# Multiplications without a reader behind the quads of three graph streams

## The chip, the cores and the metric

The kernel runs on one core of a Trainium2 chip. The metric is the device time of one launch in microseconds; lower is better. The median of three runs before the change is 6000.23 us.

The core has five engines that run side by side and wait for each other by semaphores: TensorE multiplies matrices (PE in the profile, PEld its loading of weights), VectorE (DVE) and ScalarE (ACT) work on elements, GpSimd (POOL) issues the gathers here, SyncE (SP) the other transfers. Each engine takes its own instructions in order.

## The reference, cut to what matters

A two-layer graph transformer on 6,250 nodes of 256 features with 106,250 edges, sorted by target. Each layer adds a graph attention and a linear attention to the residual, then a feed-forward by experts. The graph attentions are what the change touches:

```
h = x @ W                                   # per node and head
e = leaky_relu(a_src[src] + a_dst[dst])     # per edge
e_max = segment_max(e, dst)
alpha = exp(e - e_max[dst]) / segment_sum(...)
out = segment_sum(alpha * h[src], dst)      # per target node
```

There are three of them: one with 8 heads in layer 0, one with 4 heads and one with 1 head in layer 1.

## The kernel before

Each graph attention is a stream (stream 0, 1 and 2 here; L0, L1, L2 in the code). The edges lie in 464 slots of two units of 128 edges, where all edges of a slot belong to one block of 128 target nodes. A stream has NG2 = 58 rounds of 16 units. Round k prepares the weights of its own 16 units, and in the same pass through the loop the units of the round before, g = k - 1, are multiplied. The five engines each have a function of the stream, with one loop over the rounds.

GpSimd (`stream_gpsimd`, L955) gathers the source rows of one unit per indirect DMA into a ring of 48 units. From the 49th unit on it waits, every second unit, until TensorE has multiplied the slot that held that place (slot_mm). SyncE (`stream_sync`) fetches masks and relative targets and counts a round's rows as there when its 16 gathers have landed (L945, rows_there).

VectorE (`stream_vector`) computes the scores of round k (L989 to L994, which wait for rows_there), finds running maxima along the edges (`runs`, L1001 and L1003), carries them over the units on one row (`carry`, L1011 to L1027), forms the difference to the maximum (`reference`, L1033 to L1037), multiplies the gathered rows by their weights in four parts (`weigh`, L1046, m_ready), rescales a running sum (L1055) and adds each slot's product to its block (`add`, L1068, slot_added).

ScalarE (`stream_scalar`) copies the turned scores (L1244), writes one-hot matrices for the quads (L1227, L1230) and for the target terms (L1238, L1240), and takes the exponential (L1250) and the weights (L1252, L1253).

TensorE (`stream_tensor`) has in one pass, in this order: `turn` (L1151, the scores of round k transposed), quad 0 of round g, `edges` (L1155, L1156), quad 1, `cols` (L1161), quad 2, `expand` (L1143, sixteen small products for round k + 1), `back` (L1167, L1168), quad 3. A quad (L1180) is two slots of two f32 multiplications, each slot into one of three PSUM banks in turn; it waits for the one-hot matrices (s_ready), the weighted rows (m_ready) and, per slot, until VectorE has added the slot three before (slot_added), whose bank it takes:

```
if n >= 3:
    e.wait_ge(slot_added, n - 2)
for i in range(2):
    t = e.matmul(banks[n % 3][:, 0:YW], Sr[...], GV[...], ...)
t.then_inc(slot_mm, 1)
```

Streams 0 and 2 run alone (`Alone`). Beside stream 1 the linear attention's output stage is done (`Out1`), one block of 128 nodes per round in the first 51 rounds: its steps hang between the stream's own, on TensorE L1911 behind quad 0, L1919 behind the edges, L1927 behind quad 1, L1939 behind the columns, L1948 behind quad 2 and L1959 behind `back`. `ident` is the 128x128 identity in f32, NREL a table of 128x1024 f32 in SBUF.

Of the kernel before, what the change touches and what calls it, by code (L numbers as in the profile page):

```python
# [16 lines left out]
NB = 49  # L17
# [4 lines left out]
NS = NT + 48  # L22
# [97 lines left out]
def program(nc, A, out):  # L120
    ctx = ExitStack()
    with ctx:
        def sb(name, shape, dt=F32):
            return ctx.enter_context(nc.sbuf_tensor(name, shape, dt))

        def sem(name):
            return ctx.enter_context(nc.semaphore(name))
# [18 lines left out]
        ident = sb("ident", [128, 128])  # L146
# [5 lines left out]
        NREL = sb("NREL", [128, 2 * NSP])  # L152
# [9 lines left out]
        banks = [ctx.enter_context(nc.psum_tensor(f"ps{i}", [128, 512], F32)) for i in range(8)]  # L162
# [694 lines left out]
        def mix0_gpsimd(e):  # L857
# [24 lines left out]
        r_ready, s_ready, m_ready, slot_mm, slot_added, y_clear, den_ready, split_ready, scaled = [  # L882
            sem(n) for n in ("r_ready", "s_ready", "m_ready", "slot_mm", "slot_added", "y_clear", "den_ready", "split_ready", "scaled")]
# [18 lines left out]
        class Alone:  # L902


            def after_scores(self, e, r):
                pass

# [6 lines left out]
        def g_of(L):  # L914
            return Gflat[:, 0:48 * L.YW].rearrange("p (u n) -> p u n", n=L.YW)
# [214 lines left out]
        def stream_tensor(e, L, walk, side):  # L1130
            H, P, YW = L.H, L.P, L.YW
            GV = g_of(L)

            def expand(k, v):
                K = L.k0 + k
                if v == 0 and K:
                    e.wait_ge(e_ready, K)
                e.wait_ge(oh_ready, 2 * K + v + 1)
                for s in range(8 * k + 4 * v, 8 * k + 4 * v + 4):
                    at = bass.ds(walk.to(s, L.TS, WORDS), 3 * H)  # L1140
                    for i in range(2):
                        u = 2 * (s - 8 * k) + i
                        t = e.matmul(BK_AD[:, 3 * H * u:3 * H * u + 3 * H], OHr[v][:, 128 * (u % 8):128 * (u % 8) + 128], AD3[:, at], start=True, stop=True)  # L1143
                t.then_inc(ad_ps, 1)

            def turn(k):
                K = L.k0 + k
                if K:
                    e.wait_ge(x_ready, K)
                e.wait_ge(e_ready, K + 1)  # L1150
                e.transpose(BK_T[0:P, 0:128], AD[:, 0:P], ident[:, :]).then_inc(t_ps, 1)  # L1151

            def edges(k):
                e.wait_ge(run_ready, L.k0 + k + 1)
                e.transpose(BK_T[0:1, 128:128 + P], B2[0:P, 0:1], ident[0:P, 0:P])  # L1155
                e.transpose(BK_T[0:1, 256:256 + P], B2[0:P, 127:128], ident[0:P, 0:P]).then_inc(edge_ps, 1)  # L1156

            def cols(k):
                e.wait_ge(row_ready, L.k0 + k + 1)
                for i in range(2):  # L1160
                    t = e.matmul(BK_T[0:P, 384 + i:385 + i], ROW[0:1, i, 0:P], ones[0:1, 0:1], start=True, stop=True)  # L1161
                t.then_inc(col_ps, 1)

            def back(k):
                e.wait_ge(ex_ready, L.k0 + k + 1)
                w = BK_W[(L.k0 + k) % 2]
                e.transpose(w[:, 0:P], B2[0:P, :], ident[0:P, 0:P])  # L1167
                e.matmul(w[:, 128:128 + H], OHROW[0:1, :], DD[0:1, 0:H], start=True, stop=True).then_inc(al_ps, 1)  # L1168

            def quad(g, q):  # L1170
                Q = 4 * (L.k0 + g) + q
                e.wait_ge(s_ready, Q + 1)
                e.wait_ge(m_ready, Q + 1)
                for s in range(8 * g + 2 * q, 8 * g + 2 * q + 2):
                    n = L.s0 + s
# [3 lines that stand above are left out]
                        u = 2 * s + i  # L1179
                        t = e.matmul(banks[n % 3][:, 0:YW], Sr[:, u % 8, :], GV[:, u % 48, :], start=(i == 0), stop=(i == 1))  # L1180
                    t.then_inc(slot_mm, 1)

            e.wait_ge(split_ready, L.i + 1)
            expand(0, 0)
            expand(0, 1)
            e.wait_ge(y_clear, L.i + 1)
            for g in range(-1, NG2):
                k = g + 1
                more = k < NG2
                if more:  # L1190
                    turn(k)
                if g >= 0:
                    quad(g, 0)
                side.after_quad0(e, k)
                if more:
                    edges(k)
                side.after_edges(e, k)
                if g >= 0:
                    quad(g, 1)
                side.after_quad1(e, k)  # L1200
                if more:
                    cols(k)
                side.after_cols(e, k)
                if g >= 0:
                    quad(g, 2)
                side.after_quad2(e, k)
                if k + 1 < NG2:
                    expand(k + 1, 0)
                    expand(k + 1, 1)
                if more:  # L1210
                    back(k)
                side.after_back(e, k)
                if g >= 0:
                    quad(g, 3)

        def stream_scalar(e, L, side):
            H, D, P = L.H, L.D, L.P
# [629 lines left out]
        class Out1:  # L1847

            def after_scores(self, e, r):
# [686 lines left out]
        @block.tensor  # L2539
        def _(e):  # L2540
            walk = Walk(e, "pe")
            prep_tensor(e)
            mix0a_tensor(e)
            kv0_tensor(e)
            mix0_tensor(e)
            stream_tensor(e, L0, walk, Alone())
            meet(e, 5)
            meet(e, 6)
            ffn0_tensor(e, (Walk(e, "pe1"), walk))
            mix1a_tensor(e)  # L2550
            kv1_tensor(e)
            stream_tensor(e, L1, walk, Out1())
            meet(e, 10)
            z2_tensor(e)
            stream_tensor(e, L2, walk, Alone())
            meet(e, 12)
            route_tensor(e)
            ffn1_tensor(e, walk)
# [56 lines left out]
```

## Time and profile before

| | us |
|---|---|
| median of three runs (lowest, highest) | 6000.23 (5997.84, 6005.87) |
| the profiled execution | 6011.91 |
| its span on the engines | 6010.1 |
| TensorE busy | 4154.6 (69%) |
| VectorE busy | 3510.6 (58%) |
| GpSimd busy | 3221.1 (54%) |
| ScalarE busy | 3170.0 (53%) |
| TensorE's mean granted clock, of full speed | 0.841 |

A row of the timeline gives start and duration in us, the engine, the line, the operation, what it writes and reads, the number of records merged, and in brackets how long the engine was idle before and what it then waited for. "issue" means that nothing in the profile explains the wait. A plain f32 multiplication leaves two records, a transposition one. A row of a line's view gives the count, minimum, median and maximum of one in ns, and the first and last start in us. A row of the windows view gives the stretch, its length, the busy time of PE, PEld, DVE, ACT and POOL with their instructions, the granted clock of TensorE (1.00 is 2.4 GHz, 0.50 is 1.2 GHz), the DMA engines' busy share and GB/s. The engines' busy shares average over stages that differ; a stage is read by itself.

### The profile page before, as it was taken

How to read it: one execution, taken by the hardware profiler on the slowest of the kernel's cores; microseconds unless marked ns; L12 is line 12 of the kernel's file. 1: busy time of each engine (PE TensorE's matmuls, PEld its weight loads, DVE VectorE, ACT ScalarE, POOL GpSimd, SP SyncE). 2: the span in 40 equal slices, each digit the busy share in tenths (PEclk: the TensorE clock that was granted, in tenths of full speed). 3: DMA queues.
4: the chain of work that ended last, by engine and by line, in shares of the span. 5: the costliest groups of instructions: out<-in, count | busy, mean ns of one | idle time of the engine just before them, and what ended most of it. 6: DMA issues, size and time to landing. Idle time of an engine off the chain costs nothing. (4 is left out here: it accounts for less than half of the span.)

```text
span 6010.1 us, 75314 instructions
## 1 busy us (share of the span) xinstructions
PE 4154.6 (69%) x17891; PEld 2897.8 (48%) x17891; DVE 3510.6 (58%) x10102; ACT 3170.0 (53%) x7044; POOL 3221.1 (54%) x3353
## 2 busy tenths in 40 slices
PE   2986666666653694867888787556566666697998
PEld 1554444444442583545666565334444444333655
DVE  4367666666676536557777777645555555722111
ACT  1354666666651232348888888446666666433222
POOL 0024777777752646047777777437777777211222
PEclk9988787777875697978888988787787878898999
DMA  3193555545532344034444444234454444210010
GB/s 101 38 279 90 141 138 141 140 139 141 139 89 71 115 121 136 25 90 134 128 127 128 131 129 133 82 99 135 131 135 131 135 131 135 63 53 26 30 34 28
DMA packets 347492, 659.79 MB, mean 110 GB/s; under 512 B 78835, under 2 KB 196609, under 8 KB 346665
## 3 DMA queue, kind: packets, MB, share of 16 engines
q0 software_dynamic: 156336, 433.43, 26.4%
q1 hardware_dynamic: 190732, 221.55, 12.6%
q8 instruction: 165, 2.70, 0.2%
q14 instruction: 259, 2.11, 0.1%
HBM read 540.63 MB, written 115.42 MB: 109 GB/s over the span
## 5 line engine op out<-in xcount | busy, mean ns | idle before, releaser
L955 POOL DMA_INDIRECT AR<-D_z,SRCI x1856 | 1765.5, 951 | 932.7 <-issue 501.7
L1180 PE MATMUL ps<-AR 128*128 128x264 f32 (+2 forms) x5568 | 1754.2, 469 | 222.7 <-issue 116.5
L1180 PEld LDWEIGHTS ps<-AR 128*128 128x128 f32 x5568 | 1240.4, 233 | 529.8 <-issue 274.8
L955 POOL DMA_INDIRECT AR<-D_h,SRCI x928 | 894.5, 964 | 283.2 <-issue 250.7
L1227 ACT ACTIVATE AR<-iota_n,NREL 128x128 f32<-128x128 f32 x2784 | 881.2, 389 | 18.8 <-PE ps L1180 12.5
L1046 DVE TENSOR_TENSOR AR<-AR,ps 128x1024 f32<-128x1024 f32 x696 | 836.4, 1202 | 0.0
L1068 DVE TENSOR_TENSOR AR<-ps,AR 128x264 f32 (+2 forms) x1392 | 587.7, 422 | 159.3 <-DVE AR L1068 127.7
L1230 ACT ACTIVATE AR<-AR,ones 128x512 f32<-128x512 f32 x696 | 502.2, 722 | 23.2
L1151 PE MATMUL ps<-ident,AR 128*128 128x128 f32 (+2 forms) x174 | 60.3, 346 | 621.0 <-DVE AR L994 621.0
L992 DVE TENSOR_TENSOR AR<-AR 128x128 f32<-128x128 f32 (+2 forms) x174 | 49.0, 282 | 749.6 <-SPq L945 747.9
L1244 ACT ACTIVATE AR<-ps 128x128 f32<-128x128 f32 (+2 forms) x174 | 46.9, 269 | 719.7 <-PE ps L1151 714.5
L1240 ACT ACTIVATE AR<-AR,ones 128x1024 bf16<-128x1024 bf16 x348 | 399.5, 1148 | 11.6
L1238 ACT ACTIVATE AR<-AR,iota_p 128x1024 bf16<-128x1024 bf16 x348 | 394.5, 1134 | 19.9 <-DMA AR<-D_rel 19.9
L1151 PEld LDWEIGHTS ps<-ident,AR 128*128 128x128 f32 (+2 forms) x174 | 21.1, 121 | 674.4 <-issue 673.0
L1143 PE MATMUL ps<-AD,AR 128*128 x2784 | 196.4, 173 | 109.2 <-issue 49.3
L866 POOL TENSOR_SCALAR AR<-AR 128x512 f32<-128x512 f32 (+1 forms) x26 | 43.6, 1687 | 378.8 <-ACT AR L723 378.8
L1143 PEld LDWEIGHTS ps<-AD,AR 128*128 128x128 bf16 x2784 | 141.9, 99 | 197.8 <-issue 164.6
L2377 POOL DMA_INDIRECT out<-X x57 | 56.8, 997 | 332.4 <-DVE X L2413 322.1
L2446 PE MATMUL ps<-AR 128*128 x912 | 200.8, 381 | 18.2 <-ACT AR L2430 18.2
L1252 ACT ACTIVATE AR<-ps 128x128 f32<-128x128 f32 (+2 forms) x174 | 51.3, 295 | 307.2 <-PE ps L1168 299.0
L2135 POOL DMA_INDIRECT D_sx<-AR x49 | 47.6, 971 | 303.2 <-DVE AR L2309 291.9
L1161 PE MATMUL ps<-ones,AR 1*128 1x1 f32 (+2 forms) x696 | 72.3, 204 | 195.3 <-DVE AR L1027 194.8
(423 smaller groups left out, 7684.3 us busy)
## 6 DMA issues: line engine op xcount, KB each, us to landing
AR<-D_rel SPq DMA_DIRECT2D x348, 256.0 KB
D_sx<-AR SPq DMA_DIRECT2D x8, 6370.0 KB
AR<-D_z,SRCI POOLq DMA_INDIRECT x1856
AR<-D_h,SRCI POOLq DMA_INDIRECT x928
D_y<-AR SPq DMA_DIRECT2D x106, 128.0 KB, 1.7
AR<-in_L_ffn_Wd SPq DMA_DIRECT2D x8, 1024.0 KB, 11.9
AR<-D_mask SPq DMA_DIRECT2D x58, 128.0 KB
D_h<-AR SPq DMA_DIRECT2D x49, 132.0 KB, 1.7
```

What stands on the lines that cost most here:

```text
L955: e.indirect_dma_start(out=GV[:, u % 48, :], out_offset=None, in_=D_row[L.i], in_offset=bass.IndirectOffsetOnAxis(ap=SRCI[:, u:u + 1], axi ...
L1046: e.tensor_tensor(G, G, w, ALU.mult).then_inc(m_ready, 1)
L1068: e.tensor_tensor(o, banks[n % 3][:, 0:YW], o, ALU.add).then_inc(slot_added, 1)
L1143: t = e.matmul(BK_AD[:, 3 * H * u:3 * H * u + 3 * H], OHr[v][:, 128 * (u % 8):128 * (u % 8) + 128], AD3[:, at], start=True, stop=True)
L1151: e.transpose(BK_T[0:P, 0:128], AD[:, 0:P], ident[:, :]).then_inc(t_ps, 1)
L1161: t = e.matmul(BK_T[0:P, 384 + i:385 + i], ROW[0:1, i, 0:P], ones[0:1, 0:1], start=True, stop=True)
L1180: t = e.matmul(banks[n % 3][:, 0:YW], Sr[:, u % 8, :], GV[:, u % 48, :], start=(i == 0), stop=(i == 1))
L1227: t = e.activation(w[:, i, :], iota_n[:, :], ACT.Abs, bias=NREL[:, u:u + 1])
L1230: e.activation(w[:, :, :], w[:, :, :], ACT.Relu, bias=ones[:, 0:1], scale=-1.0).then_inc(s_ready, 1)
L1238: e.activation(OHr[v], RBr[n % 2], ACT.Abs, bias=iota_p[:, 0:1], scale=-1.0).then_inc(*ac.up())
L1240: e.activation(OHr[v], OHr[v], ACT.Relu, bias=ones[:, 0:1], scale=-1.0).then_inc(oh_ready, 1)
L2446: t = e.matmul(ps[:, 0:256], rH2[q % 2][:, m, 128 * i:128 * i + 128], Wd[:, m, bass.ds(at, 256)], start=(m == 0), stop=(m == 7))
```

## The change

A new step `keep_warm(g, q)` stands behind each quad q of round g on TensorE. It asks the side (`idle`) for a number of multiplications. If there are any, it waits, as the next quad does for its first slot, until the slot three before that one has been added, and then multiplies that often the identity by the first 512 columns of NREL into the bank which the next quad will write. Nothing reads these products, and they count on no semaphore. The numbers behind quads 0 to 3 are 2, 0, 0, 8 in streams 0 and 2; in stream 1 they are 1, 2, 1, 0 while r = g + 1 is below 51 and 2, 0, 0, 8 after that. Behind the very last quad of a stream there are none. Behind quad 1 of stream 1 the step stands after the side's own transpositions (L1927), behind quad 0 after L1911, and behind quad 2 before L1948.

```
--- before.py
+++ after.py
@@ -901,6 +901,10 @@
 
         class Alone:
 
+
+            def idle(self, r):
+
+                return 2, 0, 0, 8
 
             def after_scores(self, e, r):
                 pass
@@ -1180,6 +1184,16 @@
                         t = e.matmul(banks[n % 3][:, 0:YW], Sr[:, u % 8, :], GV[:, u % 48, :], start=(i == 0), stop=(i == 1))
                     t.then_inc(slot_mm, 1)
 
+            def keep_warm(g, q):
+
+                n = L.s0 + 8 * g + 2 * q + 2
+                times = side.idle(g + 1)[q]
+                if times and n < L.s0 + NS:
+                    if n >= 3:
+                        e.wait_ge(slot_added, n - 2)
+                    for _ in range(times):
+                        e.matmul(banks[n % 3][:, 0:512], ident[:, :], NREL[:, 0:512], start=True, stop=True)
+
             e.wait_ge(split_ready, L.i + 1)
             expand(0, 0)
             expand(0, 1)
@@ -1192,17 +1206,22 @@
                 if g >= 0:
                     quad(g, 0)
                 side.after_quad0(e, k)
+                if g >= 0:
+                    keep_warm(g, 0)
                 if more:
                     edges(k)
                 side.after_edges(e, k)
                 if g >= 0:
                     quad(g, 1)
                 side.after_quad1(e, k)
+                if g >= 0:
+                    keep_warm(g, 1)
                 if more:
                     cols(k)
                 side.after_cols(e, k)
                 if g >= 0:
                     quad(g, 2)
+                    keep_warm(g, 2)
                 side.after_quad2(e, k)
                 if k + 1 < NG2:
                     expand(k + 1, 0)
@@ -1212,6 +1231,7 @@
                 side.after_back(e, k)
                 if g >= 0:
                     quad(g, 3)
+                    keep_warm(g, 3)
 
         def stream_scalar(e, L, side):
             H, D, P = L.H, L.D, L.P
@@ -1847,6 +1867,9 @@
         class Out1:
 
 
+
+            def idle(self, r):
+                return (1, 2, 1, 0) if r < NB + 2 else (2, 0, 0, 8)
 
 
             def after_scores(self, e, r):
```

The order on TensorE in stream 0, from `back` of one round to the third quad of the next. Before:

```order
L1167 MATMUL ps<-ident,AR 128x128
L1168 MATMUL ps<-AR 128x8
L1180 MATMUL ps<-AR 128x264 x4
L1151 MATMUL ps<-ident,AR 128x128
L1180 MATMUL ps<-AR 128x264 x4
L1155 MATMUL ps<-ident,AR 1x128
L1156 MATMUL ps<-ident,AR 1x128
L1180 MATMUL ps<-AR 128x264 x4
L1161 MATMUL ps<-ones,AR 128x1 x2
```

After, where L1195 is the new step and the old lines have numbers that are 4 higher:

```order
L1171 MATMUL ps<-ident,AR 128x128
L1172 MATMUL ps<-AR 128x8
L1184 MATMUL ps<-AR 128x264 x4
L1195 MATMUL ps<-NREL,ident 128x512 x8
L1155 MATMUL ps<-ident,AR 128x128
L1184 MATMUL ps<-AR 128x264 x4
L1195 MATMUL ps<-NREL,ident 128x512 x2
L1159 MATMUL ps<-ident,AR 1x128
L1160 MATMUL ps<-ident,AR 1x128
L1184 MATMUL ps<-AR 128x264 x4
L1165 MATMUL ps<-ones,AR 128x1 x2
L1184 MATMUL ps<-AR 128x264 x4
```

Eight multiplications now stand between the last quad and the turn, two between the first quad and the edges.

The order on TensorE in stream 1, from the side's product L1959 to L1948. Before:

```order
L1959 MATMUL ps<-AR 128x256 x4
L1180 MATMUL ps<-AR 128x260 x4
L1151 MATMUL ps<-ident,AR 64x128
L1180 MATMUL ps<-AR 128x260 x4
L1911 MATMUL ps<-ident,AR 128x128 x2
L1155 MATMUL ps<-ident,AR 1x64
L1156 MATMUL ps<-ident,AR 1x64
L1919 MATMUL ps<-AR 128x256 x2
L1180 MATMUL ps<-AR 128x260 x4
L1927 MATMUL ps<-ident,AR 128x128 x2
L1161 MATMUL ps<-ones,AR 64x1 x2
L1939 MATMUL ps<-ident,AR 128x128 x2
```

After, with the old lines' numbers 4 higher in the stream's steps and 23 higher in the side's:

```order
L1982 MATMUL ps<-AR 128x256 x4
L1184 MATMUL ps<-AR 128x260 x4
L1155 MATMUL ps<-ident,AR 64x128
L1184 MATMUL ps<-AR 128x260 x4
L1934 MATMUL ps<-ident,AR 128x128 x2
L1195 MATMUL ps<-NREL,ident 128x512
L1159 MATMUL ps<-ident,AR 1x64
L1160 MATMUL ps<-ident,AR 1x64
L1942 MATMUL ps<-AR 128x256 x2
L1184 MATMUL ps<-AR 128x260 x4
L1950 MATMUL ps<-ident,AR 128x128 x2
L1195 MATMUL ps<-NREL,ident 128x512 x2
```

One stands ahead of the edges and two ahead of the columns; one more follows behind the next quad, ahead of the side's product L1948.

## Rows read from the trace of the kernel before

**Rows 1.** The windows view of the three streams, of L2465 and of a first quad; columns in the section above.
```profile
600.00:1750.00 1150.00, 761.19 (x3271) 549.25 (x3271) 782.21 (x1853) 727.72 (x1577) 872.84 (x906) 0.79 0.50 139
2640.00:3640.00 1000.00, 790.09 (x3691) 592.74 (x3690) 765.93 (x2172) 799.76 (x1756) 723.87 (x760) 0.88 0.47 129
4000.00:5150.00 1150.00, 680.31 (x3274) 485.59 (x3274) 658.92 (x1868) 719.18 (x1581) 870.33 (x919) 0.80 0.48 132
5587.00:5601.10 14.10, 14.00 (x32) 6.00 (x32) 1.90 (x8) 4.84 (x8) 4.83 (x5) 1.00 0.16 48
1001.50:1004.80 3.30, 3.30 (x10) 2.40 (x10) 2.85 (x7) 3.23 (x5) 2.69 (x3) 0.59 0.42 118
```

**Rows 2.** The view of line L1151 on TensorE in streams 0, 1 and 2.
```profile
L1151 PE MATMUL ps<-ident,AR x58: 299/444/448, 594.6 to 1752.6; 128*128 128x128 f32 x58
...
L1151 PE MATMUL ps<-ident,AR x58: 269/273/394, 2628.9 to 3826.5; 128*64 128x128 f32 x58
...
L1151 PE MATMUL ps<-ident,AR x58: 370/372/373, 4010.4 to 5153.9; 128*16 128x128 f32 x58
```

**Rows 3.** The view of line L955: gathers of stream 2; what they waited for in stream 1.
```profile
L955 POOL DMA_INDIRECT AR<-D_z,SRCI x928: 942/946/1123, 3988.2 to 5149.4; - x186
...
  PE ps L1180: 77.5, 97
```

**Rows 4.** The timeline of TensorE over one round of stream 0.
```profile
1000.24 0.30 PE L1151 MATMUL ps<-ident,AR 128*128 128x128 f32 x1 [3.39 <-DVE AR L994]
1001.33 3.44 PE L1180 MATMUL ps<-AR 128*128 128x264 f32 x8 [0.79 <-DVE AR L1046]
...
1004.71 0.27 PE L1156 MATMUL ps<-ident,AR 128*1 128x128 f32 x1
1004.86 2.02 PE L1180 MATMUL ps<-AR 128*128 128x264 f32 x8
...
1010.19 3.04 PE L1180 MATMUL ps<-AR 128*128 128x264 f32 x8 [0.57 <-issue]
...
1013.82 0.45 PE L1167 MATMUL ps<-ident,AR 128*128 128x128 f32 x1
...
1014.62 2.05 PE L1180 MATMUL ps<-AR 128*128 128x264 f32 x8
1020.61 0.30 PE L1151 MATMUL ps<-ident,AR 128*128 128x128 f32 x1 [3.94 <-DVE AR L994]
```

**Rows 5.** The timeline of VectorE in the same round.
```profile
1005.65 0.27 DVE L1011 COPY AR<-ps 1x128 f32<-1x128 f32 x1
...
1008.89 1.20 DVE L1046 TENSOR_TENSOR AR<-AR,ps 128x1024 f32<-128x1024 f32 x1
...
1019.75 0.38 DVE L992 TENSOR_TENSOR AR<-AR 128x128 f32<-128x128 f32 x1 [5.12 <-SPq L945]
```

**Rows 6.** The timeline of TensorE in the last feed-forward.
```profile
5587.08 14.00 PE L2465 MATMUL ps<-AR 128*128 128x512 f32 x32 [0.47 <-ACT AR L2424]
```

**Rows 7.** The timeline of TensorE over one round of stream 1.
```profile
3240.79 1.10 PE L1948 MATMUL ps<-AR 128*128 128x256 f32 x4 [0.74 <-ACT AR L1986]
...
3244.53 3.78 PE L1959 MATMUL ps<-AR 128*128 128x256 f32 x8
...
3253.98 0.21 PE L1155 MATMUL ps<-ident,AR 64*1 64x64 f32 x1 [0.84 <-DVE AR L1003]
...
3258.82 0.39 PE L1161 MATMUL ps<-ones,AR 1*64 1x1 f32 x4 [1.48 <-DVE AR L1027]
```

**Rows 8.** The timeline of ScalarE in a round of stream 2.
```profile
4592.67 0.27 ACT L1244 ACTIVATE AR<-ps 16x128 f32<-16x128 f32 x1 [6.11 <-PE ps L1151]
...
4603.23 0.29 ACT L1250 ACTIVATE AR<-AR 16x128 f32<-16x128 f32 x1
```

**Rows 9.** The timeline of TensorE in the same round of stream 2.
```profile
4592.26 0.37 PE L1151 MATMUL ps<-ident,AR 128*16 128x128 f32 x1 [5.95 <-DVE AR L994]
...
4604.35 0.23 PE L1167 MATMUL ps<-ident,AR 16*128 16x16 f32 x1
...
4604.73 3.30 PE L1180 MATMUL ps<-AR 128*128 128x257 f32 x8
```

More of the change, by code:

```diff
@@ L902, in program, with idle @@
         class Alone:
+            def idle(self, r):
+                return 2, 0, 0, 8
             def after_scores(self, e, r):
@@ L1181, in quad, with keep_warm @@
                     t.then_inc(slot_mm, 1)
+            def keep_warm(g, q):
+                n = L.s0 + 8 * g + 2 * q + 2
+                times = side.idle(g + 1)[q]
+                if times and n < L.s0 + NS:
+                    if n >= 3:
+                        e.wait_ge(slot_added, n - 2)
+                    for _ in range(times):
+                        e.matmul(banks[n % 3][:, 0:512], ident[:, :], NREL[:, 0:512], start=True, stop=True)
             e.wait_ge(split_ready, L.i + 1)
@@ L1194, in stream_tensor @@
                 side.after_quad0(e, k)
+                if g >= 0:
+                    keep_warm(g, 0)
                 if more:
@@ L1200, in stream_tensor @@
                 side.after_quad1(e, k)
+                if g >= 0:
+                    keep_warm(g, 1)
                 if more:
@@ L1205, in stream_tensor @@
                     quad(g, 2)
+                    keep_warm(g, 2)
                 side.after_quad2(e, k)
@@ L1214, in stream_tensor @@
                     quad(g, 3)
+                    keep_warm(g, 3)
         def stream_scalar(e, L, side):
@@ L1847, in program, with idle @@
         class Out1:
+            def idle(self, r):
+                return (1, 2, 1, 0) if r < NB + 2 else (2, 0, 0, 8)
             def after_scores(self, e, r):
```

## The prediction

> **What bounds the kernel now.** I read the streams one by one, since only they change: first the granted clock of each, then the distance of one round from the next, then one round on TensorE beside the engine that it waits for. The three streams take some 1,200 us each of the 6,010 us span, and TensorE's clock is granted at 0.79, 0.88 and 0.80 of full speed in them [rows 1]. A reader could conclude that a fifth of each stream is to be won. The distance of rounds says otherwise. A stream has 58 rounds, each opened by one transposition (L1151), so 57 distances lie between the first and the last: (1752.6 - 594.6)/57 = 20.32 us in stream 0, (3826.5 - 2628.9)/57 = 21.01 in stream 1, (5153.9 - 4010.4)/57 = 20.06 in stream 2 [rows 2]. GpSimd issues 16 gathers per round; in stream 2 the 928 stand from 3988.2 to 5149.4, so 1.2526 us each, 20.04 per round [rows 3]. Streams 0 and 2 therefore run at the pace of the gathers. TensorE is idle 3.94 us before the turn [rows 4], because VectorE is idle 5.12 us until SyncE reports the gathered rows [rows 5]. In stream 1 the gathers stood still 77.5 us for TensorE's quads [rows 3]: there the loop TensorE, VectorE, ScalarE is the slower one, by about 1 us per round.
>
> So TensorE's clock has a price only in stream 1. In streams 0 and 2 a quad takes 3.44 us at the lower level and 2.02 at the upper [rows 4], and both end before the next rows land.
>
> **The change, part by part.** It removes nothing. It adds multiplications of 128x512 in f32 without a reader: 10 in a round of streams 0 and 2 (two behind the first quad, eight behind the last), 4 in a round of stream 1 up to its fiftieth (1, 2, 1, 0), then 10.
>
> *Price of one.* The same form stands in the last feed-forward: 16 instructions of 128x512 f32 (8 blocks by 2 halves of the contraction), profiled as 32 records, take 14.00 us at a granted clock of 1.00 [rows 1, 6], so 0.875 us each. The ends are 0.44 us, were one of them a single record as the transposition by the same identity is [rows 4], and 1.75 us at the lower of the two levels. I take 0.875: same shape, type and engine, two records each since these are plain multiplications. Eight are 7.0 us, two 1.75.
>
> By the Trainium skill ("TensorE: Matmul & The Clock Gate", Back-to-back issue gap) a warm multiplication of 512 columns has a gap of 216 ns, so ten would be an estimated 2.2 us. The row disagrees by a factor of four, and "FP8 and Floating Point Precision", TensorE Precision Notes, has the reason: true FP32 takes four passes. What the smaller figure would do to the time is the first rival.
>
> *The waits.* Each group first waits for an addition of VectorE (slot_added) which the next quad would wait for anyway. Behind the last quad that addition is the second of the pair before it, already over when the quad itself starts. I cost these waits at nothing; were the additions late, the turn would be queued behind them.
>
> *Stream 0, one round, from the start of the turn.* The eight stand ahead of the next turn in TensorE's order. Now the last quad starts 14.38 us after the turn and ends at 16.4; the turn follows at 20.37 [rows 4]. The gap is 3.94 us, the eight need 7.0: the turn gets late by 3 us, and then nothing of the gathers holds it. The loop on TensorE, at full clock: the turn takes 0.30, the first quad follows at once (today it waits for VectorE until 1.09; a late turn finds that done) and ends at 2.3; two readerless ones to 4.05; the second edge starts 0.1 behind the first and takes 0.27, so VectorE can start the carry at 4.45 (today it starts 0.94 behind that edge's start, since two additions stand in between; they are over by then). From VectorE's first copy of the carry to the third quad are 1010.19 - 1005.65 = 4.54 us [rows 4, 5]: 9.0. From the third quad to back 3.63, from there to the last quad 0.80 [rows 4]: 13.4. Quad 2.0, eight 7.0: the next turn at 22.4. Starts overlap ends by some 0.1 us per quad, so I take 22.2. Cover and excess: up to 20.3 the gathers hide all; 1.9 us per round are over. That is 1.9 x 56 rounds (the first has no quads, the last no turn behind it) = +105 us. Lower end 21.7 (overlaps of 0.15, the short way back): +77. Upper end 22.9, where the dip of the clock that now follows the wait for the carry reaches into the last quad or the eight: +145.
>
> *Stream 2.* The carry is shorter here and ScalarE decides: from its copy of the turn to the exponential are 4603.23 - 4592.67 = 10.56 us without a pause [rows 8]. The copy starts 0.41 after the turn [rows 8, 9], the exponential takes 0.29, so back at 11.3, the last quad 0.38 later [rows 9] at 11.7, 2.0 for it, 7.0 for the eight: 20.7, less overlap 20.6. Against 20.06 that is 0.54 x 56 = +30 us; ends 20.1 (+2) and 21.0 (+53).
>
> *Stream 1.* Here idle stretches of TensorE are 0.84 us ahead of the edges, 1.48 ahead of the columns and 0.74 ahead of the side's product L1948 [rows 7]; the additions in them are 0.88, 1.75 and 0.88. They overfill these by 0.04, 0.27 and 0.14, of which the middle one is hidden, as the third quad waits for VectorE's third product anyway. What comes back is the clock: L1959, 8 records of 256 columns, takes 3.78 us [rows 7], where a quad of 8 records of 264 takes 2.02 at the upper level [rows 4]: up to 1.8 us per round when the dip falls there. More than about 1 us cannot be had, since the gathers' pace is next. At 20.06 the 57 rounds would take 1143 instead of 1198 us: -55 at most. I take 0.25 us per round over the pace for dips that stay (the sixteen small multiplications ahead of L1959 remain) in 47 rounds, +12, and +5 for the last six rounds, which get the eight too: -38. The upper end is 0.
>
> *Sum.* +105 + 30 - 38 = +97 us. The profiled execution took 6011.9 us around its span of 6010.1, 0.2% above the median of 6000.2 of the three runs shown; the rounds are the same in both, so I add the difference to the median: 6097 us.
>
> **The rivals.**
>
> *First, faster: the additions fit.* If the loop in stream 0 stays below 20.3 us, nothing is lost there and in stream 2, and stream 1 keeps its gain, 38 to 55 us: 5945 to 5962, say 5955. The point from which it decides is the price of one: (22.2 - 20.3)/10 = 0.19 less, 0.69 us or below. For it speaks that TensorE's idle time and its slow quads look like room for all ten. Against it stand the row of 0.875 and the in-order engine: the eight need 7.0 us where 3.94 are free. The skill's 216 ns, taken per multiplication, ends in this case. 13 in 100.
>
> *Second, the clock does not hold through the readerless ones.* A stretch of 3.3 us at about half speed, as over the first quad today (0.59 from 1001.5 to 1004.8 [rows 1]), would cost 1.65 us per round once TensorE is what the round waits for: 1.65 x 56 x 2 = +185, so about 6280. For it: the wait for the carry, today from the second quad's end at 1006.9 to the third's start at 1010.2 [rows 4], remains in stream 0. Against it: with the eight and the two TensorE works some 13 us in a row before that. 7 in 100.
>
> *Third, stream 1 gains nothing*, since the dip comes from the small multiplications behind the last addition, and the overfill costs up to 0.3 us per round: 0 to +15 there instead of -38, so 6135 to 6150. 12 in 100.
>
> **How the numbers follow.** The forecast has 68 in 100. Its lower ends give 77 + 2 - 55 = +24, its upper ones 145 + 53 - 10 = +188; the third rival lies inside. The range 6020 to 6185 leaves out the first and the second rival, 20 in 100. A measurement of this kernel tells 0.2% (12 us) from no change. Faster by more: the first rival, less 1 for its mildest form, 12. Within: 3, where a part of rival one meets a part of the forecast. Slower: 85.
>
> **What would show it.** In the changed profile the distance of rounds (first and last turn) should be about 22.2 us in stream 0, 20.6 in stream 2, 20.3 in stream 1; the eight should take 7.0 us with no idle time between them and the next turn; VectorE's wait for SyncE of 5.12 us should be gone in stream 0; the gathers should now stand waiting for TensorE's quads there, some 100 us; and the granted clock should be above 0.9 in all three. The forecast is wrong if one addition takes under 0.7 us, if the turn of stream 0 still waits for VectorE, or if quads behind the eight still take 3.4 us.

## The result

The changed kernel takes 6179.85 us (median of 8 runs, 6156.63 to 6194.0) beside 6004.34 us for the kernel before on the same chips: the ratio is 1.0288, with a 95% interval of 1.0269 to 1.0306. That is 175 us slower. A loss of 97 was forecast, with a range up to 6185.

The first line of the page of the profiled execution after the change:

```profile
span 6190.9 us, 80978 instructions
```

TensorE is busy for 5060 us where it was for 4155; the span is 180.8 us longer. Where these 180.8 us arise can be read from the first gather of each stream. Below is the gathers' view of the kernel before for streams 0 and 1 (stream 2's own row stands in [rows 3]), with the wait for TensorE's quads in stream 0 and, as the last line, in stream 2; then the view of the kernel after for streams 0, 1 and 2, for streams 0 and 2 with that wait:

```profile
L955 POOL DMA_INDIRECT AR<-D_h,SRCI x928: 942/946/1357, 571.7 to 1747.6; - x186
...
  PE ps L1180: 20.1, 66
...
L955 POOL DMA_INDIRECT AR<-D_z,SRCI x928: 940/946/1200, 2606.5 to 3821.6; - x186
...
  PE ps L1180: 15.5, 51
```

```profile
L959 POOL DMA_INDIRECT AR<-D_h,SRCI x928: 940/946/1354, 571.8 to 1867.7; - x186
...
  PE ps L1184: 146.9, 72
...
L959 POOL DMA_INDIRECT AR<-D_z,SRCI x928: 940/946/1179, 2752.2 to 3945.3; - x186
...
L959 POOL DMA_INDIRECT AR<-D_z,SRCI x928: 940/946/1115, 4127.2 to 5308.2; - x186
...
  PE ps L1184: 50.3, 100
```

From the first gather of stream 0 to that of stream 1 it is now 2752.2 - 571.8 = 2180.4 us and was 2606.5 - 571.7 = 2034.8: +145.6. From there to the first gather of stream 2 it is 1375.0 and was 1381.7: -6.7. From there to the end it is 6190.9 - 4127.2 = 2063.7 and was 6010.1 - 3988.2 = 2021.9: +41.8. The sum is 180.7. The gathers of stream 0 wait 146.9 us for the quads where they waited 20.1, those of stream 2 50.3 where they waited 15.5.

The turns of the three streams after the change, which answer to [rows 2]:

```profile
L1155 PE MATMUL ps<-ident,AR x58: 272/272/448, 594.8 to 1892.0; 128*128 128x128 f32 x58
...
L1155 PE MATMUL ps<-ident,AR x58: 269/272/395, 2774.6 to 3963.2; 128*64 128x128 f32 x58
...
L1155 PE MATMUL ps<-ident,AR x58: 272/273/373, 4149.5 to 5328.2; 128*16 128x128 f32 x58
```

They give (1892.0 - 594.8)/57 = 22.76 us per round in stream 0, 20.85 in stream 1 and 20.68 in stream 2, against 20.32, 21.01 and 20.06. The granted clock, which answers to [rows 1], the number ahead of the last two in each row:

```profile
600.00:1860.00 1260.00, 1104.21 (x4290) 693.72 (x4291) 789.74 (x1820) 703.76 (x1543) 860.60 (x899) 0.90 0.46 126
2785.00:3785.00 1000.00, 906.74 (x4143) 624.28 (x4142) 782.84 (x2217) 815.11 (x1793) 737.72 (x774) 0.94 0.48 132
4140.00:5300.00 1160.00, 1021.71 (x4295) 627.28 (x4296) 657.60 (x1837) 700.49 (x1550) 862.46 (x911) 0.96 0.48 130
```

It rose from 0.79, 0.88 and 0.80 to 0.90, 0.94 and 0.96. The rise bought nothing in streams 0 and 2, whose rounds got longer.

One round of stream 0 on TensorE, as in [rows 4], in which the granted clock is 1.00 throughout:

```profile
1028.09 0.27 PE L1155 MATMUL ps<-ident,AR 128*128 128x128 f32 x1
1028.20 1.95 PE L1184 MATMUL ps<-AR 128*128 128x264 f32 x8
...
1035.72 0.60 PE L1165 MATMUL ps<-ones,AR 1*128 1x1 f32 x4 [1.86 <-DVE AR L1031]
1036.89 2.02 PE L1184 MATMUL ps<-AR 128*128 128x264 f32 x8 [0.57 <-issue]
...
1040.01 0.31 PE L1171 MATMUL ps<-ident,AR 128*128 128x128 f32 x1
...
1040.56 2.05 PE L1184 MATMUL ps<-AR 128*128 128x264 f32 x8
1042.45 7.03 PE L1195 MATMUL ps<-NREL,ident 128*128 128x512 f32 x16
1049.31 0.27 PE L1155 MATMUL ps<-ident,AR 128*128 128x128 f32 x1
```

The eight (16 records) start at once behind the last quad and end where the turn begins. From turn to turn are 21.22 us without an idle stretch between the last quad and the turn, where 3.94 us were idle before. VectorE, which waited 5.12 us for the gathered rows [rows 5], now finds them there and waits for ScalarE's copy of the turn:

```profile
1041.36 0.39 DVE L996 TENSOR_TENSOR AR<-AR 128x128 f32<-128x128 f32 x1
...
1050.00 0.42 DVE L1005 TENSOR_TENSOR_SCAN AR<-AR 128x128 f32<-128x128 bf16 x1 [5.18 <-ACT AR L1264]
```

Counted over its turns, 35 of 57 rounds are longer, at 22 to 25 us (the second one 27.4). The one from 1071.3 to 1096.1 takes 24.8 us:

```profile
1080.10 3.86 PE L1184 MATMUL ps<-AR 128*128 128x264 f32 x8 [0.57 <-issue]
...
1085.13 3.89 PE L1184 MATMUL ps<-AR 128*128 128x264 f32 x8
1088.81 7.48 PE L1195 MATMUL ps<-NREL,ident 128*128 128x512 f32 x16
1096.12 0.27 PE L1155 MATMUL ps<-ident,AR 128*128 128x128 f32 x1
```

The granted clock of that round is 0.79. The windows row of its slow part:

```profile
1079.50:1089.70 10.20, 9.63 (x38) 7.03 (x38) 7.26 (x15) 4.99 (x14) 7.76 (x9) 0.50 0.52 150
```

For 10.2 us TensorE stood at the lower level, over the third quad (3.86 instead of 2.02), the last quad (3.89 instead of 2.05) and the start of the eight (7.48 instead of 7.03). A stretch at the lower level is called a dip from here on.

In stream 2 the same eight end where the turn begins, but TensorE does not wait for the carry. It waits for ScalarE, ahead of the third quad and ahead of `back`:

```profile
4481.88 0.27 PE L1155 MATMUL ps<-ident,AR 128*16 128x128 f32 x1
...
4488.79 1.98 PE L1184 MATMUL ps<-AR 128*128 128x257 f32 x8 [0.93 <-ACT AR L1250]
...
4492.92 0.23 PE L1171 MATMUL ps<-ident,AR 16*128 16x16 f32 x1 [0.76 <-ACT AR L1270]
...
4495.14 7.03 PE L1195 MATMUL ps<-NREL,ident 128*128 128x512 f32 x16
4502.00 0.27 PE L1155 MATMUL ps<-ident,AR 128*16 128x128 f32 x1
```

A round without a dip takes 20.12 us here. From the third turn on 15 rounds of 55 have a dip; it begins about 11 us behind the turn, where `back` and the last quad stand, and such a round takes 21.7 us or more. So the clock falls there although TensorE is never idle for longer than those 0.93 us.

### The profile page after: what moved, and what is told of

Same layout as the page of the kernel before. It is cut to its first block and busy times, and to the rows that moved or that the text cites. A ratio compares the mean times of both kernels' runs of the same rounds, so it can differ in the third digit from the quotient of the medians.

```text
span 6190.9 us, 80978 instructions
## 1 busy us (share of the span) xinstructions
PE 5059.7 (82%) x20723; PEld 3261.9 (53%) x20723; DVE 3547.9 (57%) x10102; ACT 3155.1 (51%) x7044; POOL 3213.6 (52%) x3353
## 5 line engine op out<-in xcount | busy, mean ns | idle before, releaser
L1184 PE MATMUL ps<-AR 128*128 128x264 f32 (+2 forms) x5568 | 1505.5, 417 | 137.4 <-ACT AR L1250 72.8
L1195 PE MATMUL ps<-NREL,ident 128*128 128x512 f32 x2832 | 1294.2, 598 | 0.0
L1184 PEld LDWEIGHTS ps<-AR 128*128 128x128 f32 x5568 | 1085.0, 204 | 387.0 <-issue 133.1
L1195 PEld LDWEIGHTS ps<-NREL,ident 128*128 128x128 f32 x2832 | 541.6, 194 | 519.0 <-issue 495.6
L1264 ACT ACTIVATE AR<-ps 128x128 f32<-128x128 f32 (+2 forms) x174 | 46.8, 269 | 990.2 <-PE ps L1155 990.1
L1250 ACT ACTIVATE AR<-AR,ones 128x512 f32<-128x512 f32 x696 | 502.4, 722 | 23.2
L1005 DVE TENSOR_TENSOR_SCAN AR<-AR 128x128 f32<-128x128 bf16 (+2 forms) x174 | 72.8, 418 | 664.5 <-ACT AR L1264 664.2
L1258 ACT ACTIVATE AR<-AR,iota_p 128x1024 bf16<-128x1024 bf16 x348 | 394.6, 1134 | 20.3 <-DMA AR<-D_rel 20.3
L1147 PE MATMUL ps<-AD,AR 128*128 x2784 | 207.8, 174 | 120.4 <-issue 52.0
L1147 PEld LDWEIGHTS ps<-AD,AR 128*128 128x128 bf16 x2784 | 146.2, 100 | 217.6 <-issue 187.4
L2488 PE MATMUL ps<-AR 128*128 128x512 f32 (+1 forms) x480 | 202.2, 580 | 7.2 <-ACT AR L2447 7.2
L2469 PEld LDWEIGHTS ps<-AR 128*128 128x128 f32 x912 | 172.1, 190 | 52.7 <-issue 29.9
```

What stands on the lines that cost most here:

```text
L1195: e.matmul(banks[n % 3][:, 0:512], ident[:, :], NREL[:, 0:512], start=True, stop=True)
L1250: e.activation(w[:, :, :], w[:, :, :], ACT.Relu, bias=ones[:, 0:1], scale=-1.0).then_inc(s_ready, 1)
L1258: e.activation(OHr[v], RBr[n % 2], ACT.Abs, bias=iota_p[:, 0:1], scale=-1.0).then_inc(*ac.up())
L2469: t = e.matmul(ps[:, 0:256], rH2[q % 2][:, m, 128 * i:128 * i + 128], Wd[:, m, bass.ds(at, 256)], start=(m == 0), stop=(m == 7))
L2488: t = e.matmul(banks[2 + n % 4][:, 0:w], W1[:, k, 128 * m:128 * m + 128], rxt3[q % 2][:, k, 0:w], start=(k == 0), stop=(k == 1))
```

## The experiments

**The parts alone.** Only stream 1 keeps its multiplications (in this and the following edits `...` stands for lines left out):

```
 class Alone:
...
-    return 2, 0, 0, 8
+    return 0, 0, 0, 0
...
 class Out1:
...
-    return (1, 2, 1, 0) if r < NB + 2 else (2, 0, 0, 8)
+    return (1, 2, 1, 0) if r < NB + 2 else (0, 0, 0, 0)
```

> The readerless multiplications stand in stream 1 alone, 1, 2, 1, 0 in its first 50 rounds; streams 0 and 2 have none. Theory one (in streams 0 and 2 the eight stand ahead of the turn in TensorE's order and make its loop longer than the gathers' 20.06 to 20.32 us; stream 1 gains a little clock): streams 0 and 2 back at 20.3 and 20.1 us per round, stream 1 at 20.8, about 5990 us. Rival (the whole change costs through something shared, such as the waits or the gathers' transfers, also in stream 1): 6010 to 6030 us, with stream 1 at 21.0 or more.

Measured: 5985.29 us, ratio 0.9963 (0.9949 to 0.9977). Streams 0 and 2 are back at their old pace, stream 1 runs at 20.62 us per round. This part by itself makes the kernel faster, by 0.2 to 0.5%.

The others alone:

```
 class Out1:
...
-    return (1, 2, 1, 0) if r < NB + 2 else (2, 0, 0, 8)
+    return (0, 0, 0, 0) if r < NB + 2 else (2, 0, 0, 8)
```

> They stand in streams 0 and 2 and in the last seven rounds of stream 1 alone. Theory one: stream 0 at 22.8 us per round, stream 2 at 20.7, stream 1 at 21.0 with its last rounds longer than before; about 6190 us. Rival (a cost of the whole change that is shared): clearly less than the 6180 us of the full change.

Measured: 6208.6 us, ratio 1.0336 (1.0318 to 1.0354), with rounds of 22.76, 21.14 and 20.72 us in streams 0, 1 and 2. The two parts add up, +3.36% and -0.37% against +2.88% together, within the intervals. The whole loss comes from streams 0 and 2 and the last rounds of stream 1.

**The waits without the multiplications.**

```
 if n >= 3:
     e.wait_ge(slot_added, n - 2)
-for _ in range(times):
-    e.matmul(banks[n % 3][:, 0:512], ident[:, :], NREL[:, 0:512], start=True, stop=True)
```

> The waits of the change remain and the multiplications are left out. Theory one: no cost, 6000 to 6010 us, rounds at 20.3, 21.0 and 20.1 us. Rival (the earlier waits for VectorE's additions hold up what stands behind them on TensorE): a good part of the 175 us, 6050 us or more.

Measured: 5997.87 us, ratio 0.999 (0.998 to 1.0). The earlier waits cost nothing that can be measured. Stream 1's rounds are 20.76 us in this profile and 21.01 in the one of the kernel before, so the rounds of stream 1 differ by some 14 us in total between profiles without any multiplication of the change.

**Half of the eight.** The first pair of lines is that of `Alone`, the second that of `Out1`, here and below:

```
-    return 2, 0, 0, 8
+    return 2, 0, 0, 4
...
-    return (1, 2, 1, 0) if r < NB + 2 else (2, 0, 0, 8)
+    return (1, 2, 1, 0) if r < NB + 2 else (2, 0, 0, 4)
```

> Four behind the last quad instead of eight, all else as in the change. Theory one: TensorE's loop in stream 0 is 21.1 - 3.5 = 17.6 us at full clock, up to 20 with a dip, so the gathers hide it: 20.3 us per round, 20.1 in stream 2, together about 5995 us. Rival (each multiplication costs its own time or a share of it): half of what the eight cost, about 6090 us.

Measured: 6000.49 us, ratio 0.9989 (0.998 to 0.9999). Stream 0's turns:

```profile
L1155 PE MATMUL ps<-ident,AR x58: 272/300/447, 595.7 to 1749.8; 128*128 128x128 f32 x58
```

That is 20.25 us per round: the cost is gone altogether and not by half. Its rounds without a dip go down to 17.7 us, about the 17.6 expected of the loop, and the gathers bring the mean to their own pace: a loop below that pace is hidden.

**The same ten in other places.** Two are moved from behind the last quad to behind the second, where TensorE waits for the carry:

```
-    return 2, 0, 0, 8
+    return 2, 2, 0, 6
...
-    return (1, 2, 1, 0) if r < NB + 2 else (2, 0, 0, 8)
+    return (1, 2, 1, 0) if r < NB + 2 else (2, 2, 0, 6)
```

> The same ten per round in streams 0 and 2, two of them moved from behind the last quad into the wait behind the second: 2, 2, 0, 6. Theory one (what counts is what stands between the last quad and the turn, plus the dips of the clock that follow the empty wait): stream 0's loop 21.1 - 1.75 = 19.4 us at full clock and no dips, so hidden: 20.3 and 20.1 us per round, about 5995 us. Rival (ten multiplications load TensorE too much wherever they stand): as the change, 6150 to 6200 us.

Measured: 6002.99 us, ratio 0.9997 (0.9986 to 1.0009). As much work as in the change, and no loss. The load as such is not what costs. The windows row of stream 0:

```profile
600.00:1750.00 1150.00, 1062.39 (x4392) 657.00 (x4392) 787.67 (x1857) 721.84 (x1578) 869.91 (x906) 0.98 0.52 140
```

With the same ten per round the granted clock is 0.98 where the change has 0.90, and 7 rounds of 56 have a dip instead of 37. The run changes two things at once, since it also has two fewer ahead of the turn.

**More work, less time.** Two more behind the second quad, and the eight stay:

```
-    return 2, 0, 0, 8
+    return 2, 2, 0, 8
...
-    return (1, 2, 1, 0) if r < NB + 2 else (2, 0, 0, 8)
+    return (1, 2, 1, 0) if r < NB + 2 else (2, 2, 0, 8)
```

> Two more than the change in streams 0 and 2, behind the second quad: 2, 2, 0, 8. Theory one with the dips: they fit into the 1.9 us wait for the carry, the clock stays up, and stream 0 runs every round at its 21.1 to 21.3 us instead of 22.8, stream 2 at 20.1 to 20.3 instead of 20.7; about 6060 us, faster than the change with more work. Rival (the dips have another cause, the surplus of stream 0 is load): stream 0 at 22.8 to 24.5 us per round, 6180 us or more.

Measured: 6093.52 us, ratio 1.014 (1.0124 to 1.0157), half the loss of the change with 12 multiplications per round instead of 10. In stream 0 the two fill TensorE's wait for the carry to 0.16 us, where the changed kernel waits 1.86 us:

```profile
1016.32 0.60 PE L1165 MATMUL ps<-ones,AR 1*128 1x1 f32 x4 [0.16 <-DVE AR L1031]
```

The windows row of stream 0 and its turns:

```profile
600.00:1830.00 1230.00, 1154.53 (x4617) 702.64 (x4618) 806.15 (x1862) 719.84 (x1578) 869.54 (x907) 0.98 0.49 131
```

```profile
L1155 PE MATMUL ps<-ident,AR x58: 272/273/448, 595.7 to 1829.8; 128*128 128x128 f32 x58
```

The granted clock is 0.98 where the change has 0.90, and a round takes (1829.8 - 595.7)/57 = 21.65 us instead of 22.76; most rounds take 20.9 to 21.9, nine of 56 still dip and take 23.2 us or more. In stream 2, where the two fill the wait ahead of the third quad, one round still dips, and the mean fell from 20.68 to 20.16. The total is some 30 us above what was expected; about 20 of them are those dips in stream 0.

**The eight without the two behind the first quad**, and nothing in stream 1:

```
-    return 2, 0, 0, 8
+    return 0, 0, 0, 8
...
-    return (1, 2, 1, 0) if r < NB + 2 else (2, 0, 0, 8)
+    return (0, 0, 0, 0) if r < NB + 2 else (0, 0, 0, 0)
```

> Eight behind the last quad in streams 0 and 2, without the two behind the first quad, and nothing in stream 1. Theory one: stream 0's loop 21.1 - 1.75 = 19.4 us at full clock, but 21.8 in the rounds whose dip falls on the last quad and the eight; with dips in three rounds of five 20.9 us per round, +35 us there; stream 2 hidden at 20.1; about 6040 us. Rival (a part of the cost of the change does not come from TensorE's order): 6090 us or more. Second rival (the eight alone are hidden): 6004 us.

Measured: 6257.14 us, ratio 1.0413 (1.0397 to 1.0429). Theory one was 217 us short and the second rival 253; only the first rival's 6090 us or more covers the time, which is more than the change's with less work. Stream 0's turns, the second half of one round on TensorE, and the windows of that round and of its slow part:

```profile
L1155 PE MATMUL ps<-ident,AR x58: 272/272/447, 596.4 to 1947.9; 128*128 128x128 f32 x58
```

```profile
1027.59 3.86 PE L1184 MATMUL ps<-AR 128*128 128x264 f32 x8 [0.17 <-issue]
...
1032.62 3.89 PE L1184 MATMUL ps<-AR 128*128 128x264 f32 x8
1036.30 7.22 PE L1195 MATMUL ps<-NREL,ident 128*128 128x512 f32 x16
1043.36 0.27 PE L1155 MATMUL ps<-ident,AR 128*128 128x128 f32 x1
```

```profile
1019.40:1043.30 23.90, 21.08 (x75) 13.77 (x74) 14.11 (x33) 12.74 (x28) 15.16 (x16) 0.79 0.45 119
1026.50:1036.70 10.20, 10.03 (x40) 7.84 (x41) 7.36 (x15) 6.12 (x15) 7.76 (x9) 0.50 0.64 167
```

Nearly every round takes 23.9 us and has 10.2 us at the lower level, again from the third quad to the start of the eight. The one round without a dip, from the turn at 1688.68 to that at 1709.11, takes 20.4. So, as far as this one round can show it, the surplus of stream 0 over the gathers' pace is the clock alone: 3.5 us in a round with a dip, and 193 us in the 57 rounds. Stream 2, at 20.98 us per round, adds 52. Taking the two away shortens stream 0's loop at the upper level by 0.7 us, from 21.1 to 20.4, and turns dips in some rounds into a dip in nearly all.

**Where the dips of stream 1 come from.** In the changed kernel L1982 is slow (over 2.1 us) in 20 of 48 rounds. TensorE in such a round, from the side's product L1971 to its other product L1982:

```profile
3145.27 1.16 PE L1147 MATMUL ps<-AD,AR 128*128 x8
3146.71 1.20 PE L1147 MATMUL ps<-AD,AR 128*128 x8 [0.28 <-issue]
...
3148.60 3.78 PE L1982 MATMUL ps<-AR 128*128 128x256 f32 x8
```

The sixteen small multiplications (L1147) take 2.6 us from 3145.27 to 3147.9, with TensorE idle for 0.28 us between them, for a reason that the profile does not name, and L1982, 8 records, then takes 3.78. So the readerless one, which stands ahead of L1971, was moved behind it, right ahead of the sixteen, and streams 0 and 2 got none:

```
 if g >= 0:
     quad(g, 2)
-    keep_warm(g, 2)
 side.after_quad2(e, k)
+if g >= 0:
+    keep_warm(g, 2)
...
-    return 2, 0, 0, 8
+    return 0, 0, 0, 0
...
-    return (1, 2, 1, 0) if r < NB + 2 else (2, 0, 0, 8)
+    return (1, 2, 1, 0) if r < NB + 2 else (0, 0, 0, 0)
```

> As the run with stream 1 alone, but the one multiplication behind the third quad stands behind the side's product, right ahead of the sixteen small ones. Theory (the dips that stay in stream 1 come from those sixteen, at which TensorE waits for its own sequencer; with work ahead of them the sequencer gets ahead): no dips, 20.1 us per round, 5960 to 5970 us. Rival (the dips come from elsewhere, or the multiplication delays the loop by its 0.88 us): as that run or slower, 5985 to 6010 us.

Measured: 5959.04 us, ratio 0.9916 (0.9901 to 0.993), faster than both kernels and than the run with stream 1 alone (0.9963), from which only the place of the one differs. The same place on TensorE, and stream 1's turns:

```profile
3133.52 1.02 PE L1195 MATMUL ps<-NREL,ident 128*128 128x512 f32 x2
3134.38 1.21 PE L1147 MATMUL ps<-AD,AR 128*128 x16
...
3136.03 1.99 PE L1983 MATMUL ps<-AR 128*128 128x256 f32 x8
```

```profile
L1155 PE MATMUL ps<-ident,AR x58: 270/272/394, 2629.6 to 3777.9; 128*64 128x128 f32 x58
```

In this round the sixteen take 1.2 us and L1983 (the same product) 1.99; a round takes (3777.9 - 2629.6)/57 = 20.15 us: the gathers' pace. Over the stream the sixteen take 1.24 us in the median, where they take 2.07 in the changed kernel, so the 0.86 us of the readerless one are paid back by the small ones behind it. Not all dips are gone, though the theory had it so: L1983 is still slow in 6 of 48 rounds.

One ahead of the side's product and one behind it:

```
     keep_warm(g, 2)
 side.after_quad2(e, k)
+if g >= 0:
+    keep_warm(g, 2)
```

As in the run before, streams 0 and 2 and the last rounds of stream 1 have none.

> As the run before, with one multiplication ahead of the side's product and one behind it. Theory: no dips either, the loop up to 0.3 us longer than there but still at the gathers' pace: 5960 to 5975 us. Rival (each delays the loop): 20.9 us per round, 6000 us.

Measured: 5963.9 us, ratio 0.9926 (0.9913 to 0.994). As expected; the one ahead of the side's product adds nothing.

And the one behind the side's product as the only one in the kernel; against the run with it behind the side alone:

```
-    return (1, 2, 1, 0) if r < NB + 2 else (0, 0, 0, 0)
+    return (0, 0, 1, 0) if r < NB + 2 else (0, 0, 0, 0)
```

> One multiplication per round in stream 1, behind the side's product and ahead of the sixteen small ones, and nothing else of the change. Theory (its place is what counts): stream 1 at 20.2 to 20.5 us per round, about 5965 us. Rival (the three ahead of the edges and the columns hold the clock as well): dips come back in every second round, 20.8 us per round, about 5990 us.

Measured: 5965.45 us, ratio 0.9926 (0.9913 to 0.994). One instruction per round gives nearly all of the gain. A dip still comes in half of the rounds, yet in another place, and the side's product (L1983) is slow in none:

```profile
3137.33 2.95 PE L1184 MATMUL ps<-AR 128*128 128x260 f32 x8 [0.41 <-issue]
3140.07 1.80 PE L1972 MATMUL ps<-AR 128*128 128x256 f32 x4
...
3142.57 0.55 PE L1147 MATMUL ps<-AD,AR 128*128 x16
...
3143.55 1.99 PE L1983 MATMUL ps<-AR 128*128 128x256 f32 x8
```

It falls on the third quad (2.95) and L1972 (1.80). Behind them the small ones go in 0.55 us, and L1983 and the last quad run at the upper level; the rounds stay at 20.2 us. The rival's return of the dips came true, and without its price. Whether the shorter sixteen or the faster product behind them pays is not separated by a run: both come with the one multiplication.

## Why the prediction was right, and where it was not

*The bound* was read rightly. Streams 0 and 2 ran at the gathers' pace and had nothing to gain; stream 1's loop had about 1 us. The four behind the last quad (hidden) and the eight (not hidden) show the gathers' pace as the threshold, and the gathers now wait for the quads in stream 0, 146.9 us where some 100 were forecast.

*The price of one* was right: 16 records in 6.86 us from their first start to the turn, 0.86 us each, against 0.875. Their place was right too, directly between the last quad and the turn. The waits cost nothing, as said.

*The loop at full clock* was sized too long, 22.2 us in stream 0 and 20.6 in stream 2. The rounds without a dip measure 20.9 to 21.4 and 20.1. In stream 0 a quad takes 1.8 to 1.9 us from its start to the next instruction's where I put 1.9 to 2.0; the way from the third quad to back is 3.12 instead of 3.63, and from there to the last quad 0.55 instead of 0.80, since I had taken both from a round in which the clock fell. In stream 2 `back` comes 11.04 us behind the turn instead of 11.3. At full clock stream 2 hides nearly all of the ten, as the first rival had it (20.12 us against the gathers' 20.06), and stream 0 is only 0.8 us per round over, some 45 us.

*The clock* was sized too small. I left 0 to 0.7 us per round for dips. They cost 22.76 - 21.1 = 1.7 us per round in stream 0 and 20.68 - 20.1 = 0.6 in stream 2, so 95 of the 139 us that stream 0's rounds lost, and nearly all of stream 2's 35. In stream 0 the place is the one that both the forecast's upper end and the second rival name, the wait for the carry, and the rival's 1.65 us per round is about what they cost; I gave it 7 in 100. Two runs show it: with two of the ten moved into that wait, and with two more in it, the rounds with a dip fall from 37 to 7 and 9 of 56, and the second is faster than the change with more work.

In stream 2 the place was not foreseen: TensorE waits there for ScalarE and not for the carry, and the rival's price per round, meant for both streams, is nearly three times what it lost. Before the change the clock fell in every round of stream 0 too, and cost nothing under the gathers; the eight in TensorE's order gave it a price.

So the loss of streams 0 and 2, forecast as loop and nearly no dips, was mostly dips: two errors of opposite sign, by luck, which made the forecast look better than its steps. Two of the signs that I had named show it: the granted clock in stream 0 is 0.90 and not above, and though the first quad behind the eight always runs at the upper level, the third and the last take up to 3.86 and 3.89 us. My 3.44 us for a quad at the lower level was itself mixed, from a stretch with a granted clock of 0.59.

*The end of a stream* was counted wrongly. I left out the eight ahead of a stream's very last quads, as no turn follows them; but those quads do. From a stream's last turn to the end of its last quad it is now 30.0, 29.0 and 28.1 us and was 24.4, 23.4 and 22.6. That is some 6 us per stream: +145.6 and +41.8 from gather to gather or end, against +139 and +35 by the 57 rounds.

*Stream 1* was to give 38 us and gave 6.7 in these two profiles, less than the 14 us by which profiles differ there. The run with that part alone shows the halves: with no eight in the last seven rounds the stream runs at 20.62 us per round and the kernel gains 0.37%, some 22 us. Of the 55 us at most I had expected 43 from that part: 33 us and not 12 are missing, while L1982 is still slow in 20 of 48 rounds. The eight in the last rounds cost 13 us and not 5, since the last eight distances of turns sum to 161.9 us and were 148.7 before. The first two rounds that have them ran at 14.7 and 16.9 us before, since the gathers were ahead by then, and now take 23.5 and 20.3; I had priced them against the gathers' pace, which was not what they stood against.

In the sum of the upper ends I took -10 for stream 1, whose own upper end was 0; nothing else rests on it. The sign was right because of the in-order argument. Between the two profiles the size was missed by 34 us in stream 0 and 5 in stream 2, where the dips outweigh the shorter loop, by 31 in stream 1 and by 13 at the ends of streams 0 and 2.

## What to carry to other kernels

Work without a reader kept TensorE's clock up here where it filled a wait, but it stands in the engine's order: put it into a wait that the trace shows, and make it shorter than that wait. Ahead of the step for which the other engines wait, it lengthens the loop by its whole time (four more, 17.7 to 21.1 us here), and what exceeds the pace of the stage's bound is paid, the dips of the clock with it. Its best place here was right ahead of a run of short instructions: one multiplication per round there was worth 0.74%, and the whole change, with ten in most rounds, lost 2.88%.

## What the runs showed that I had not expected

With the eight behind the last quad, less filling work elsewhere gave a lower clock and more time: with 8, 10 and 12 readerless multiplications per round the granted clock in stream 0 was 0.79, 0.90 and 0.98 and a round took 23.7, 22.76 and 21.65 us. With 8 the rounds repeat at 23.9 us each with 10.2 us at the lower level in the same place. Why the two behind the first quad, some 5 us ahead of the place where the clock falls, decide whether it falls in each round or in some, stays open; without them TensorE is also idle for longer, 0.51 us ahead of the second quad and 2.15 instead of 1.86 ahead of the carry, and no run separates their work from these waits and from the shift in time that they give to the rest. The number alone does not decide: with six in all (2, 0, 0, 4) stream 0's clock was 0.90, with ten in other places (2, 2, 0, 6) 0.98.

The sixteen small multiplications of a round, which take their addresses from registers, took 1.24 us in the median over stream 1 (0.55 to 1.88) with the multiplication right ahead of them, 1.08 as the only one of the kernel, and 2.07 (0.55 to 2.66) in the changed kernel, where the side's product stands between. So their length changed, and not only the clock. That they wait for TensorE's own sequencer, as was expected, is not shown: the profile names nothing for their waits.
